# A token's row scaled one pipeline step after its statistics, and loads moved ahead, in a graph layer with experts

**Profile.** One profiled execution on the slowest core, in us unless ns is written; L12 is line 12 of the kernel. 1 busy time (PEld: TensorE's weight loads), 2 busy tenths in 40 slices (PEclk: granted clock), 3 DMA queues, 4 the chain that ended last, 5 costly groups with the idle time before them and its releaser, 6 DMA issues.

```text
span 2427.9 us, 39596 instructions
## 1 busy us (share of the span) xinstructions
PE 2072.5 (85%) x11841; PEld 1685.3 (69%) x11841; DVE 1792.2 (74%) x3458; ACT 1499.6 (62%) x1989; POOL 1351.5 (56%) x1195
## 2 busy tenths in 40 slices
PE   0289669895798398999969999999999999999997
PEld 0266446663566266666648888888888888888886
DVE  5699969897698598999556666766766766666763
ACT  5788468784586387888335555555555555555553
POOL 0366466554465365555326676766655655665664
PEclk9999879997798698999979999999999999999998
DMA  8999659795598297987146666666666666666663
GB/s 344 402 356 338 245 208 345 289 349 197 197 344 307 99 342 301 347 326 279 38 159 152 154 155 162 158 148 159 156 145 161 156 143 161 147 154 161 157 145 35
DMA packets 239553, 523.27 MB, mean 216 GB/s; under 512 B 56230, under 2 KB 158055, under 8 KB 204508
## 3 DMA queue, kind: packets, MB, share of 16 engines
q1 hardware_dynamic: 162060, 428.09, 47.8%
q0 software_dynamic: 77184, 92.56, 20.6%
q10 hardware_dynamic: 80, 0.02, 0.0%
HBM read 510.74 MB, written 63.06 MB: 236 GB/s over the span
## 4 chain that ended last, share of the span: by engine, by line
PE 53%; DVE 21%; issue 10%; POOL 8%; DMA 3%; ACT 2%; POOLq 1%; SPq 1%; DVEq 0%; ACTq 0%
DVE idx L899 16%; PE bank L1306 15%; PE bank L1307 15%; PE bank L1308 15%; POOL near L529 6%; PE bank L1341 2%; PE bank L1234 2%; ACT sign_sb L658 1%; DMA adj_sb<-in_adj 1%; POOL rstd L543 1%; DVE idx_more L928 1%; DVE sign_sb L921 1%; PE bank L1252 1%; DMA near<-xn_d,idx_more 1%; PE bank L1274 1%
## 5 line engine op out<-in xcount | busy, mean ns | idle before, releaser
L529 POOL DMA_INDIRECT near<-xn_d,idx x512 | 526.4, 1028 | 475.6 <-issue 247.6
L899 DVE FIND_INDEX8 idx<-ones,sign_sb 128x8 uint32<-128x8200 bf16 x64 | 556.4, 8694 | 0.0
L658 ACT ACTIVATE sign_sb<-adj_sb,minus_half 128x8192 bf16<-128x8192 int32 x64 | 455.3, 7115 | 111.8 <-DVEq L948 104.9
L603 POOL DMA_INDIRECT gathered<-rows_d,slot_ids x256 | 297.1, 1161 | 378.1 <-DVE slot_ids L1101 243.6
L623 POOL DMA_INDIRECT out<-y_sb,add_ids x256 | 434.7, 1698 | 107.3 <-issue 85.9
L739 ACT ACTIVATE silu<-bank 128x512 f32<-128x512 f32 x256 | 151.8, 593 | 453.4 <-PE bank L1308 453.4
L1306 PE MATMUL bank<-slots_high,w_high 128*128 128x512 f32 x1024 | 407.2, 398 | 11.6 <-issue 9.7
L1308 PE MATMUL bank<-slots_high,w_low 128*128 128x512 f32 x1024 | 400.6, 391 | 0.0
L1307 PE MATMUL bank<-slots_low,w_high 128*128 128x512 f32 x1024 | 400.1, 391 | 0.0
L1120 DVE TENSOR_TENSOR eh_sb<-silu,bank 128x512 f32<-128x512 f32 x256 | 175.4, 685 | 269.4 <-ACT silu L739 269.4
L1114 DVE TENSOR_TENSOR w_low<-w_sb,w_high 128x1024 fp32r<-128x1024 f32 x192 | 234.5, 1222 | 90.2 <-ACT w_high L759 89.4
(11 more groups left out here) (141 smaller groups left out, 3435.4 us busy)
## 6 DMA issues: line engine op xcount, KB each, us to landing
adj_sb<-in_adj SPq DMA_DIRECT2D x256, 1024.0 KB
w_sb<-in_w SPq DMA_DIRECT2D x192, 512.0 KB, 4.2
rows_d<-row SPq DMA_DIRECT2D x64, 160.0 KB
sign_sb<-in_x SPq DMA_DIRECT2D x8, 1024.0 KB, 8.3
xn_d<-adj_sb SPq DMA_DIRECT2D x8, 1024.0 KB, 8.0
xn_sb<-xn_d SPq DMA_DIRECT2D x64, 128.0 KB
near<-xn_d,idx POOLq DMA_INDIRECT x512, 6.0
x_sb<-in_x SPq DMA_DIRECT2D x64, 128.0 KB
```

Source lines behind the costliest of these rows:

```text
L529: pool.indirect_dma_start(out=out_ap, out_offset=None, in_=xn_d, in_offset=bass.IndirectOffsetOnAxis(idx_ap, 0), bounds_check=T - 1, oob_i ...
L603: pool.indirect_dma_start(out=gathered[s][:, q, :], out_offset=None, in_=rows_d, in_offset=bass.IndirectOffsetOnAxis(slot_ids[t.slot(4)][: ...
L658: act.activation(sign_sb[:, i.slot(2), 0:T], adj_sb[:, i.slot(2), :], ACT.Sign, bias=minus_half[:, :], scale=1.0, accum_out=sign_sum[:, i. ...
L899: dve.max_index(idx[i.slot(4)][:, :], ones8[:, :], sign_sb[:, s, :]).then_inc(idx_ready, 1)
```

**Old kernel.**

| | before |
|---|---|
| time, median of 3 (lowest to highest) | 2430.06 us (2428.66 to 2432.71) |
| the profiled execution: its own time / its span | 2429.64 us / 2427.9 us |
| busy: PE, VectorE, ScalarE, GpSimd | 85%, 74%, 62%, 56% |
| first and last start of a find (L899) | 77.7 us, 1158.7 us |
| one find of 8 indices, VectorE L899, x64 | 8694 ns |
| one further round's find, VectorE L928, x3 | 8694 ns |
| remainder of one expert weight after rounding, VectorE L1114, x192 | 1222 ns |
| mean granted TensorE clock over the span | 0.944 |
| same, 180 to 300 us / 600 to 900 us / 960 to 1010 us | 0.96 / 0.84 / 1.00 |

**Computes.**

```python
def reference(x, adj, ...):                      # x: 8192 x 256, adj: 8192 x 8192 int32, about 2 ones a row
    x = x + gnn(layernorm(x), adj)               # mean of a row's first 64 neighbours, two projections, leaky ReLU
    x = x + ffn(layernorm(x))                    # top 8 of 64 experts, capacity 512, plus a shared FFN
    return x

def gnn(X, A, W_nb, b_nb, W_line, b_line):
    nb_mean = (keep @ X) / max(cnt, 1)           # keep: the neighbours that count
    return leaky(X @ W_line.T + b_line) + where(cnt > 0, leaky(nb_mean @ W_nb.T + b_nb), 0)

def ffn(x):
    topw, topi = top_k(softmax(x @ gate_w.T + bias), 8);  topw = topw / (sum(topw) + 1e-8)
    routed = sum over the 8: topw * expert(x)    # expert: silu(x @ w1) * (x @ w3) @ w2
    return routed + silu(x @ ws1) * (x @ ws3) @ ws2
```

**Change tried.** In the token stage all that follows the statistics comes one step later (LAG 6): root, shift, row, gate and shared FFN. GpSimd's step takes the root first, then the eight gathers, then the further rounds of the tile before. TensorE's product with ws2 now stands ahead of the sums of the neighbours. The second and third adjacency loads are issued ahead of the projection weights, and the engines wait for those weights and the bias later; the zero fills and the first two experts' w1 and w3 are issued when the last sign is done, and these are rounded and split ahead of the expert loop.

```diff
-        mv = tsb("mv", [P, 2])
+        mv = tsb("mv", [P, 2, 2])
-        LAG = 5
+        LAG = 6
 sync:
+            for s in range(LN_OUT):
+                sp.wait_ge(ln_stored[s], 16 * (CHUNKS // LN_OUT))
+            adj_load(Tile(0, 1))
...
+            xn_load(Tile(0, 0))
+            adj_load(Tile(0, 2))
             for dst, src in ((w_line_sb, w_line_t), (w_nb_sb, w_nb_t), (gate_sb, gate_t),
                              (ws1_sb, ws1), (ws3_sb, ws3), (ws2_sb, ws2)):
...
-            sp.dma_start(rows_d[T:T + C, :].rearrange("(p q) n -> p (q n)", p=P), zeros[:, :])\
-              .then_inc(spare_out, 16)
...
             def step(i, valid):
+                if valid(1) and not valid(0):
+                    sp.wait_ge(sign_done, NT)
+                    for e in range(2):
+                        for part, src in enumerate((w1, w3)):
+                            sp.dma_start(w13_sb[e][:, part, :, :], ...).then_inc(w13_in[e], 16)
+                    ... (the two zero fills)
 gpsimd:
             def step(i, valid):
+                if valid(4):
+                    second_root(i.back(4))
+                if valid(0):
+                    ...
+                    for k in range(NBR):
+                        gather(near[:, i.slot(4), k, :], idx[i.slot(4)][:, k:k + 1], near_in[i.slot(4)][k // 4])
                 if valid(1):
                     t = i.back(1)
                     pool.wait_ge(flag_ready, t.n + 1)
...
                     pool.nop().then_inc(near_whole, 1)
-                if valid(0):
...
-                        if k == 2 and valid(3):
-                            second_root(i.back(3))
-                elif valid(3):
-                    second_root(i.back(3))
 scalar:
-            act.wait_ge(weights_in, 16 * 12)
-            act.activation(bias_high[:, :], bias_sb[:, :], ACT.Copy).then_inc(bias_paired, 1)
...
             def step(i, valid):
                 if valid(-1):
                     sign(i.back(-1))
+                if not i.at_least(1):
+                    act.wait_ge(weights_in, 16 * 12)
+                    act.activation(bias_high[:, :], bias_sb[:, :], ACT.Copy).then_inc(bias_paired, 1)
...
-                if valid(3):
-                    t = i.back(3)
+                if valid(4):
+                    t = i.back(4)
                     act.wait_ge(shift_done, t.n + 1)
...
+            for e in range(2):
+                for part in range(2):
+                    round_w13(Tile(0, e), part)
 vector:
+                if tg and ts:
+                    row_shift(ts)
                 if tg:
                     g.wait()
                     g.did(dve.bn_stats(stats[:, :], x1[:, s4, :]))
...
-                    dve.bn_aggr(mv[:, :], stats[:, :]).then_inc(mv_done, 1)
+                    dve.bn_aggr(mv[:, tg.slot(2), :], stats[:, :]).then_inc(mv_done, 1)
...
-                if valid(3):
-                    row_shift(i.back(3))
+                if valid(4) and not valid(3):
+                    row_shift(i.back(4))
...
+            split_w13(Tile(0, 0))
+            split_w13(Tile(0, 1))
 tensor:
-            pe.wait_ge(weights_in, 16 * 12)
-            pe.wait_ge(bias_paired, 5)
...
+                if valid(5):
+                    t = i.back(5)
+                    pe.wait_ge(ht_copied, t.n + 1)
...
+                        last = pe.matmul(ps_y, lhsT=h_t[:, h, :], rhs=ws2_sb[:, h, :],
+                                         start=(h == 0), stop=(h == IC - 1))
+                    last.then_inc(y_done, 1)
                 if valid(1):
                     t = i.back(1)
...
                     last.then_inc(sums_done, 1)
-                if valid(4):
-                    t = i.back(4)
-                    pe.wait_ge(ht_copied, t.n + 1)
...
```

More of the change, by code:

```diff
@@ L396, in _ @@
                     adj_load(Tile(0, 0))
[L397 to L403, removed]
-            sp.dma_start(rows_d[T:T + C, :].rearrange("(p q) n -> p (q n)", p=P), zeros[:, :])\
-              .then_inc(spare_out, 16)
-            sp.dma_start(out[T:T + C, :].rearrange("(p q) n -> p (q n)", p=P), zeros[:, 0:CQ * D])\
-              .then_inc(spare_out, 16)
             for s in range(LN_OUT):
@@ L426, in _ @@
             adj_load(Tile(0, 2))
+            for dst, src in ((w_line_sb, w_line_t), (w_nb_sb, w_nb_t), (gate_sb, gate_t),
+                             (ws1_sb, ws1), (ws3_sb, ws3), (ws2_sb, ws2)):
+                sp.dma_start(dst[:, :, :], src.rearrange("(k p) n -> p k n", p=P)).then_inc(weights_in, 16)
+            for r in range(2):
+                for part, src in enumerate((b_line, b_nb, gate_b)):
+                    sp.dma_start(bias_sb[r:r + 1, part * D:min((part + 1) * D, 2 * D + E)],
+                                 src.rearrange("(a n) -> a n", a=1)).then_inc(weights_in, 16)
             def step(i, valid):
@@ L430, in step @@
                     adj_load(i.back(-3))
+                if valid(1) and not valid(0):
+                    sp.wait_ge(sign_done, NT)
+                    for e in range(2):
+                        for part, src in enumerate((w1, w3)):
+                            sp.dma_start(w13_sb[e][:, part, :, :], src[e:e + 1, :, :].rearrange("e (k p) n -> p (e k) n", p=P))\
+                              .then_inc(w13_in[e], 16)
+                    sp.dma_start(rows_d[T:T + C, :].rearrange("(p q) n -> p (q n)", p=P), zeros[:, :])\
+                      .then_inc(spare_out, 16)
+                    sp.dma_start(out[T:T + C, :].rearrange("(p q) n -> p (q n)", p=P), zeros[:, 0:CQ * D])\
+                      .then_inc(spare_out, 16)
                 if valid(-1):
@@ L445, in step @@
                       .then_inc(row_out[t.slot(4)], 16)
-                if valid(5):
-                    t = i.back(5)
+                if valid(6):
+                    t = i.back(6)
                     sp.wait_ge(base_done, t.n + 1)
@@ L478, in expert @@
                     load_ranks(i.back(-2))
+                s = i.slot(2)
                 if i.at_least(2):
                     sp.wait_ge(w13_split, 2 * (i.n - 1))
[L481 to L484, removed]
+                    for part, src in enumerate((w1, w3)):
+                        sp.dma_start(w13_sb[s][:, part, :, :], src[bass.ds(i.n, 1), :, :].rearrange("e (k p) n -> p (e k) n", p=P))\
+                          .then_inc(w13_in[s], 16)
                 if i.at_least(2):
@@ L537, in second_root @@
                 apart(pool)
-                pool.tensor_scalar(root_sb[:, :], mv[:, 1:2], EPS, None, ALU.add).then_inc(root_link, 1)
+                pool.tensor_scalar(root_sb[:, :], mv[:, t.slot(2), 1:2], EPS, None, ALU.add).then_inc(root_link, 1)
                 pool.wait_ge(root_link, t.n + 1)
@@ L557, in step @@
             def step(i, valid):
+                if valid(4):
+                    second_root(i.back(4))
+                if valid(0):
+                    pool.wait_ge(idx_ready, i.n + 1)
+                    pool.wait_ge(near_zeroed, i.n + 1)
+                    apart(pool)
+                    for k in range(NBR):
+                        gather(near[:, i.slot(4), k, :], idx[i.slot(4)][:, k:k + 1], near_in[i.slot(4)][k // 4])
                 if valid(1):
@@ L643, in _ @@
             act.wait_ge(c_pool, N_POOLC)
-            act.wait_ge(weights_in, 16 * 12)
-            act.activation(bias_high[:, :], bias_sb[:, :], ACT.Copy).then_inc(bias_paired, 1)
-            act.activation(ones_pair[:, :], ones_two[:, :], ACT.Copy).then_inc(bias_paired, 1)
             def zero_near(i):
@@ L664, in step @@
                     sign(i.back(-1))
-                if valid(4):
-                    t = i.back(4)
+                if not i.at_least(1):
+                    act.wait_ge(weights_in, 16 * 12)
+                    act.activation(bias_high[:, :], bias_sb[:, :], ACT.Copy).then_inc(bias_paired, 1)
+                    act.activation(ones_pair[:, :], ones_two[:, :], ACT.Copy).then_inc(bias_paired, 1)
+                if valid(5):
+                    t = i.back(5)
                     act.wait_ge(max_link, 2 * (t.n + 1))
@@ L731, in _, with round_w13 @@
                .then_inc(totals_out, 16)
+            def round_w13(t, part):
+                act.wait_ge(w13_in[t.slot(2)], 32 * (t.round(2) + 1))
+                act.activation(w13_high[t.slot(2)][:, part, :, :], w13_sb[t.slot(2)][:, part, :, :], ACT.Copy)\
+                   .then_inc(w13_rounded, 1)
+            for e in range(2):
+                for part in range(2):
+                    round_w13(Tile(0, e), part)
             def expert(i, valid):
@@ L756, in expert @@
                     round_hidden(t, 1)
[L757 to L760, removed]
                 if valid(0):
@@ L780, in expert @@
                                        ACT.Copy, scale=w_slot[:, t.slot(4), q:q + 1]).then_inc(e_y_copied, 1)
-                if valid(0) and not valid(2):
-                    round_w13(i, 0)
-                    round_w13(i, 1)
                 if valid(1):
@@ L870, in _ @@
```

(66 more changed lines are left out.)

**After the run.** New time over old: 0.9744, so faster.

| | before | after |
|---|---|---|
| time, median of 4 (lowest to highest) | 2429.56 us (2428.66 to 2432.71) | 2367.64 us (2364.54 to 2372.09) |
| after / before | | 0.9744 (95% interval 0.9725 to 0.9763) |
| the profiled execution: its own time / its span | 2429.64 us / 2427.9 us | 2364.54 us / 2362.8 us |
| mean granted TensorE clock | 0.944 | 0.965 |

The first fence is from the page of the kernel after: its span, the busy time of the engines, and the granted clock in 40 slices.

What follows compares the result with a forecast made beforehand. VectorE was taken to set the token stage's pace, waiting each step for GpSimd's root. Terms -15 - 24 - 5 - 3 + 6 = -41 us, less 9 us for low-clock steps, gave 2398 us, range 2372 to 2424 us.

Steps and rivals of the forecast that it cites:

- three tiles with further rounds: Token stage, VectorE's wait for GpSimd's root beside such tiles: 3 x 17 us at most, of which 24 us counted.
- 8 us a tile: Gain counted per tile with further rounds, as late sums make TensorE's gate and shared FFN reach VectorE late two steps on.
- Ordinary steps: Token stage: VectorE's 0.44 us root waits go, about 21 us; 15 counted, other engines being close to its 14.33 us.
- The start: ScalarE idles 14.98 us before the bias, ahead of the first sign; 5 us won, not 10, as adjacency loads share DMA engines.
- The deduction of 9 us for steps at a low TensorE clock: Token stage: 9 us taken off the forecast gain of 41 us for steps at a low TensorE clock.
- The strongest way to slower: ws2 product (1.89 us) in the sums-to-row loop costs some 20 slow-clock steps 1.9 us each: +12 us; slower's chance 0.12.
- Drain and entry to the experts: Extra drain step costs up to 8.7 us, 6 counted; two 1222 ns splits ahead of the first expert's products give about 3.

**Why the prediction was right in its direction and wrong in its size.**

The direction held: after the change the kernel took 2367.64 us, where it took 2429.56 us, and VectorE's waits for the root fell from 76.8 us in 51 steps to 2.2 us in 3. The prediction gave 2398 us, and its range ended at 2372 us. By the profiled executions, which differ by 65 us where 32 were forecast, it missed by 28 us in the three steps with further rounds, 8 in ordinary steps and 9 in a deduction for the clock, all to the same side, and by 5 at the start and 7 in the expert stage to the other side.

- **Main cause: three tiles with further rounds.** The three steps that hold a further round took 167.52 us between finds and take 115.46 us, 52 of the 65 us by which the two profiled executions differ. VectorE used to wait 17.0 to 17.3 us in each for a root that GpSimd computed behind the further rounds and three more gathers. That the change takes these waits away was foreseen.
- **The step that failed most: the prediction counted only 24 us of these waits of 51 us**, 8 us a tile, for it expected TensorE, late with the sums of such a tile, to hold VectorE up two steps on and so to give back 9 us of each 17. Almost nothing was given back. TensorE waited only 1.01, 1.94 and 1.56 us for the late gathers. The next steps took 15.79, 21.02 and 15.57 us before and 15.73, 20.90 and 15.40 us after, and the steps behind those are 1.5 us longer, all three together. What it takes was shown by undoing parts. With the further rounds put back ahead of the next gathers, the root is again late, one step on, and the kernel takes 2386.63 us. With TensorE's ws2 product put back behind the sums, VectorE waits for that product, and the three next steps are 10.8 us longer. With only the further rounds moved behind the next gathers in the kernel before, the three steps are 51.8 us shorter, the steps behind them 55.5 us longer, and the time is 2435.35 us: without the lag (the root and all that follows it one step later) and the early ws2 product, late rounds win nothing. The prediction read the early product only as a cost. The lag with the old order on GpSimd and on TensorE was not tried.
- **Ordinary steps were mis-sized:** 15 us were counted, as the other engines were thought too close to VectorE's own 14.33 us. The 52 other steps behind the ninth find won 22.9 us, on average 0.44 us, as much as the wait of an ordinary step for the root; 29 of them now take 14.27 to 14.39 us. TensorE stands less as well: its waits for the scaled row fell from 102.1 us to 10.1 us.
- **The start has the wrong sign:** 5 us were to be won. The first find does start 16 us sooner, but the second waits for the bias, whose load now stands behind two adjacency tiles and the projection weights; VectorE waits 23.5 us. The kernel before waited 21.4 us for the bias too, but ahead of its first find. With weights and bias put back ahead of the second adjacency load, and the bias made ready ahead of the first sign, the kernel takes 2357.72 us, so this part costs 9.9 us. A comparison of before and after hides it, for the ninth find starts at 186.2 us in both: what the new start costs there, 7.0 us, the rest of the change had won. It is the only part of the change that was shown to make it slower as a whole.
- **The deduction of 9 us for steps at a low TensorE clock was wrong:** the mean granted clock rose from 0.944 to 0.965, and of the 52 other steps only four became longer, by 2.2 us together. The strongest way to slower was that the ws2 product, ahead of the sums, lengthens a loop that sets the slow steps; with the product put back the time is 2368.08 us, no different, so that this is ruled out here.
- **Drain and entry to the experts:** 6 us lost and 3 us won were counted, 3 in all; from the last find to the third expert the changed kernel is 3.0 us slower. Here the sum was right by luck: the stretch to the first expert's transposes is 7.5 us longer (83.68 us, not 76.14) and the one from there to the third's 4.5 us shorter (30.13 us, not 34.65), so that both terms were 1.5 us too small.
- **Not foreseen and not settled:** from the third expert to the end the profiled execution is 6.85 us longer, though the repeated part of that loop does the same work. Stretches without a turn of the loop agree to 0.01 us (17.94 us an expert); the four that hold a turn took 20.69, 20.82, 21.42 and 20.86 us before and 24.67, 22.88, 21.13 and 23.33 us after, 8.2 us more. It comes with the change: in the profiled executions all four kernels with the lag took 1165.1 to 1168.0 us from the third expert to the end, and both without it 1158.4 and 1158.5 us. Which part of the change does it stays open; no run was made for it. Nor was one made for the first two experts' early weights or the late zero fills by themselves.

**What to carry to other kernels.**

A consumer that waits for a small result inside another engine's in-order program waits for all that stands ahead of it there; look first at the few rare steps in which that is long, not at the 0.44 us of the common one. Then follow each such wait to the next engine: here moving one item only moved the wait (51.8 us gone, 55.5 us back), and in the changed kernel undoing the order on GpSimd or on TensorE brought 30.2 or 10.8 us of it back in the next steps. When a load is moved ahead, list what now stands behind it in its queue, small loads above all, and which engine meets the first of them.

**What the runs showed of the hardware that was not expected.**

- A step that turns the eight-step loop takes about 5 us more than its neighbours, before and after: 450.19 to 470.65 us is 20.46 us before, 428.56 to 448.09 us is 19.53 us after, and VectorE stood 5.06 us at one turn with nothing in the profile to wait for. The page "Runtime: NRT & Kernel Launch" of the Trainium skill (section "Instruction fetch mechanics") says that a taken branch to code outside the fetched window stalls the engine. No run here shows the fetch itself, so the cause of the 5 us stays open.
- The same three weight loads took the sync engine 3.74 us to issue ahead of the second and third adjacency tiles, and 11.62 us behind them. Behind those two tiles, eight loads of 1 MB, the issue itself became a place to wait.
- A further gather, which adds to its destination, takes GpSimd 1.55 us and a plain one 1.00 us in the changed kernel.
